# A four-layer graph attention kernel: preparing each layer in pairs of blocks, with the next layer's weights and the first row factors made ready elsewhere

## The chip, the cores and the metric

The kernel runs on one core of a Trainium2 chip, in one launch. The metric is the device time of an execution in microseconds (us). Four compute engines with instruction streams of their own work here: TensorE (PE in the rows; its weight loads are PEld), VectorE (DVE), ScalarE (ACT) and GpSimd (POOL). SyncE (SP) does nothing but issue transfers, and ScalarE and GpSimd issue some too. Engines meet only at semaphores.

## The reference, cut to what matters

Each of four layers normalises the rows of `x` (4096 rows of 256 values), attends over a dense 0/1 adjacency matrix `adj` (4096 x 4096) and adds the result to `x`:

```python
h = jnp.maximum(_layernorm(x, axis=-1), 0.0)
x = x + layer(h, adj)          # layers 0, 1 (two GAT stages), 2, 3

# a GAT stage (layer 0: one head, no W; layer 1: two stages of 4 heads, elu behind each)
h = jnp.einsum('nf,hfd->hnd', x, W)
f1 = jnp.einsum('hnd,hd->hn', h, a[:, :D])
f2 = jnp.einsum('hnd,hd->hn', h, a[:, D:])
e = jax.nn.leaky_relu(f1[:, :, None] + f2[:, None, :], ALPHA)
att = jax.nn.softmax(jnp.where(adj[None, :, :] > 0, e, NEG), axis=-1)
out = jnp.einsum('hnm,hmd->hnd', att, h)

# layer 2: 8 heads, a bias for each pair of rows, softmax over the other axis
curv_pair = jnp.abs(curv_feats[:, None, :] - curv_feats[None, :, :])
logits = leaky_relu(e_l[:, None, :] + e_r[None, :, :]) + gate * jnp.einsum('ijf,hf->ijh', curv_pair, Wc)

# layer 3: 4 heads, scores of exactly 0 are left out of the softmax, and
out = out + bias + inputs @ proj_w.T + proj_b
```

## The kernel before

All is fp32. `x` stays in on-chip memory for the whole run, as 32 blocks of 128 rows (`NB`). There are five stages, named l0, l1a, l1b, l2 and l3; in the rows the digit of a tile's name is dropped for l0, l2 and l3 (`l_hs`), so those are told apart by time. Each stage is two phases, `prepare` and then `attend` (`attend_pairwise` in l2). A phase is a block of five instruction streams, and all engines meet at a barrier behind it.

**prepare** works on one block of 128 rows at a time. VectorE takes the row statistics (L311) and works out `rstd` and `shift` with ScalarE's square root between (L319 to L327); ScalarE normalises a block into `rows` (L217); TensorE transposes it into PSUM (L256); VectorE copies it into `turned` (L353); TensorE multiplies it with `wcat` (L266), which holds the layer's weights and, in 2 columns per head, the weights folded with the two attention vectors (L341, L343, at the start of the phase, when the weights have landed). Layer 0 has no weights and multiplies with an identity matrix loaded from memory. ScalarE copies the product into `hs` (the values) and `ij` (the two terms per head, L228, L230). VectorE adds up the values of four blocks at a time into `vparts` (L374). The transposed block of layer 3 is also multiplied with `proj_w` (L271) and added to `x`, and its bias is added to all of `x` in one instruction (L389).

Behind the last block stands a tail: VectorE's maximum `pm` of the terms (L390), GpSimd's all-reduce `M` of it over the partitions, exponentials on ScalarE (`q`, `knee`, `fi`), the rest of the value sums (`vsum`, L414), VectorE's scaling of the values by `q` in four quarters (L420), and SyncE's writes to DRAM: four of `aux` (the scaled values, a quarter each, L175), and `irow` (the row factors `fi`, transposed by TensorE, L181). SyncE waits until they have landed before the barrier.

**attend** takes 4 tiles of 1024 rows (`it`), and in each the 32 blocks of the other index. ScalarE's queue first loads the row factors of the tile, broadcast to all partitions (`rowf`, L540, 2 MB; layer 3 also `raw`, L543); SyncE loads a tile of the transposed adjacency and one of `aux` for each block into a ring of 4 (8 in l0); VectorE makes the weights `w` from both (L654); TensorE contracts them with the values (L770, L781 in l0). In layer 3 ScalarE first makes `edges` from `raw` and the adjacency tile (L555, L558). `attend_pairwise` builds pair biases by TensorE (L1192) and weights by VectorE (L1091), with tiles of 512 rows. Its phase is preceded in prepare by bounds on the curvature terms (L425 to L447), which stand in VectorE's stream behind the tail's first operations.

The order on each engine is that of the code; nothing is scheduled by a planner.

Of the kernel before, what the change touches and what calls it, by code (L numbers as in the profile page):

```python
# [17 lines left out]
F32 = mybir.dt.float32  # L18
# [22 lines left out]
UN = 8  # L41
# [26 lines left out]
def prepare(nc, sem, ps, keep, layer):  # L68

    name, nh, d, src, norm = layer["name"], layer["nh"], layer["d"], layer["src"], layer["norm"]
    C = F + 2 * nh
    proj = layer.get("proj")
    x, mean_v, ident, ones = keep["x"], keep["mean_v"], keep["ident"], keep["ones"]
# [16 lines left out]

    def values(t):
        return t[:, :, 0:CA].rearrange("p b (h e) -> p b h e", e=e)[:, :, :, 0:d]
    FK = max(1, nh * NB // P)
    FR = min(P, nh * NB)
    with ExitStack() as ctx:
        def sb(what, shape):
            return ctx.enter_context(nc.sbuf_tensor(f"{name}_{what}", shape, F32))
        hs = sb("hs", [P, NB, CX])  # L100
        ij = sb("ij", [P, NB, 2 * nh])
        wcat = sb("wcat", [P, KC, C])
        vecs = sb("vecs", [P, 2, F])
# [7 lines left out]
        top = sb("top", [P, 1])  # L111
        shifted = sb("shifted", [P, NB, nh])
        vparts = sb("vparts", [P, NB // 4, CA])
        vsum = sb("vsum", [P, CA])
        fi = sb("fi", [P, nh, NB])
        fit = sb("fit", [P, 2 * FK, P])
        if proj:
            wproj = sb("wproj", [P, KC, F])
            pbias = sb("pbias", [P, 2, F])
        if pair:  # L120
# [9 lines left out]
            wrow = sb("wrow", [P, nh, NF])  # L130
# [1278 lines left out]
```

## Time and profile before

| | |
|---|---|
| median of 3 runs | 6036.51 us (6036.51 to 6038.87) |
| the profiled execution | 6037.49 us, span 6035.8 us |
| PE busy | 5474.0 us (91%) |
| DVE busy | 5204.7 us (86%) |
| ACT busy | 3426.9 us (57%) |
| granted TensorE clock, mean of the span | 0.960 |

The shares are means over ten phases with different limits: in the attention of l0, l1a and l1b TensorE hardly pauses, in that of l2 VectorE. The five prepare phases with the way to the first contraction behind each take 558.9 us of the span together, and in those TensorE is busy for 253.55 us. "PEclk" is the clock granted to TensorE in a stretch, in parts of 2.4 GHz (0.50 is the lower of its two levels, 1.2 GHz, throughout).

### The profile page before, as it was taken

Reading aid. Unit: us, or ns where it says so; the run is one execution under the profiler, and the core shown is the slowest. Engines: PE = TensorE matmul, PEld = TensorE weight load, DVE = VectorE, ACT = ScalarE, POOL = GpSimd, SP = SyncE. Lnnn points to the kernel's source line nnn. Section 1 sums busy time; section 2 is a strip of 40 time slices with the busy share of each in tenths; the row PEclk is TensorE's granted clock in tenths of the full one; section 3 lists DMA queues with packets and bytes.
Section 4 is the critical chain, followed back from the end, with each engine's and each line's share of the span. In section 5 each row is a group of like instructions: output and inputs, shape, how many; then the busy total and the mean of one; then the engine's idle time right before and its main releaser. Section 6 shows DMA issues by size and latency. Waiting matters only on the chain. (4 is left out here: it accounts for less than half of the span.)

```text
span 6035.8 us, 107142 instructions
## 1 busy us (share of the span) xinstructions
PE 5474.0 (91%) x37907; PEld 3085.3 (51%) x37907; DVE 5204.7 (86%) x5897; ACT 3426.9 (57%) x6128; POOL 25.9 (0%) x50
## 2 busy tenths in 40 slices
PE   5998699998799996699999999999999997599997
PEld 3444322223222222588888888888888886122222
DVE  6766688886788886699999999999999996799997
ACT  2001211112111112698989899898989894588886
POOL 0000000000000000000000000000000000000000
PEclk8999899998899998899999999999999998799999
DMA  4553465553556554544445454544444441443433
GB/s 139 186 187 121 155 215 207 205 190 120 201 197 233 206 190 127 83 56 66 64 59 69 52 77 55 73 56 72 56 72 55 60 53 48 164 128 107 129 101 100
DMA packets 403817, 714.14 MB, mean 118 GB/s; under 512 B 35793, under 2 KB 311857, under 8 KB 395313
## 3 DMA queue, kind: packets, MB, share of 16 engines
q1 hardware_dynamic: 387674, 602.30, 42.1%
q0 software_dynamic: 5760, 71.31, 3.0%
q10 hardware_dynamic: 10176, 37.75, 1.9%
q8 instruction: 132, 2.16, 0.2%
q14 instruction: 75, 0.61, 0.0%
HBM read 609.56 MB, written 101.68 MB: 118 GB/s over the span
## 5 line engine op out<-in xcount | busy, mean ns | idle before, releaser
L1192 PE MATMUL ps<-pair_coef,l_att_diff 121*128 121x128 f32 x16384 | 1917.1, 278 | 37.9 <-DMA l_att_diff<-krow 25.9
L1192 PEld LDWEIGHTS ps<-pair_coef,l_att_diff 121*128 121x128 f32 x16384 | 1867.3, 193 | 142.6 <-ACT x L1007 80.3
L1091 DVE SCALAR_TENSOR_TENSOR x<-l_att_rowf,j_part,x 128x512 f32<-128x512 f32 x2048 | 1378.8, 744 | 70.6 <-ACT x L1007 70.1
L997 ACT ACTIVATE l_att_diff<-pair_cj,pair_ci 96x256 f32 (+1 forms) x3328 | 1432.7, 502 | 0.0
L1007 ACT ACTIVATE x<-ps 128x1024 f32<-128x1024 f32 x1024 | 1037.3, 1013 | 262.1 <-PE ps L1192 261.7
L1101 DVE TENSOR_TENSOR l_att_wsum<-l_att_wsum,x 128x3072 f32<-128x3072 f32 x248 | 830.6, 3349 | 0.0
L654 DVE SCALAR_TENSOR_TENSOR l1a_att_w<-l1a_att_rowf,j_part,l1a_att_adj 128x1024 f32<-128x1024 f32 x512 | 621.5, 1279 | 96.0 <-PE ps L748 51.6
L654 DVE SCALAR_TENSOR_TENSOR l1b_att_w<-l1b_att_rowf,j_part,l1b_att_adj 128x1024 f32<-128x1024 f32 x512 | 621.7, 1279 | 91.4 <-PE ps L748 56.0
L654 DVE SCALAR_TENSOR_TENSOR l_att_w<-l_att_rowf,j_part,l_att_edges 128x1024 f32<-128x1024 f32 x512 | 623.6, 1280 | 16.8 <-DVE l_att_edges L647 11.9
L770 PE MATMUL ps<-l_att_w,l_att_aux 128*64 128x512 f32 x2048 | 500.3, 613 | 116.6 <-DVE l_att_w L654 113.6
L558 ACT ACTIVATE l_att_edges<-l_att_raw,j_part 128x1024 int8<-128x1024 f32 x512 | 548.0, 1152 | 93.2 <-DVE l_att_w L654 93.2
L770 PE MATMUL ps<-l1b_att_w,l1b_att_aux 128*64 128x512 f32 x2048 | 481.4, 611 | 65.6 <-DVE l1b_att_w L654 63.0
L770 PE MATMUL ps<-l1a_att_w,l1a_att_aux 128*64 128x512 f32 x2048 | 480.6, 610 | 62.6 <-DVE l1a_att_w L654 60.0
L781 PE MATMUL ps<-l_att_w,l_att_aux 128*128 128x512 f32 x1024 | 444.8, 595 | 29.4 <-DVE l_att_w L654 26.7
L770 PEld LDWEIGHTS ps<-l_att_w,l_att_aux 128*64 128x64 f32 x2048 | 127.6, 138 | 481.2 <-DVE l_att_w L654 318.1
L770 PEld LDWEIGHTS ps<-l1b_att_w,l1b_att_aux 128*64 128x64 f32 x2048 | 137.6, 139 | 396.8 <-issue 223.7
L770 PEld LDWEIGHTS ps<-l1a_att_w,l1a_att_aux 128*64 128x64 f32 x2048 | 137.3, 139 | 392.8 <-issue 223.2
L781 PEld LDWEIGHTS ps<-l_att_w,l_att_aux 128*128 128x128 f32 x1024 | 194.2, 191 | 271.5 <-issue 235.9
L549 ACT ACTIVATE l1a_att_arows<-l1a_att_arows 128x4096 f32<-128x4096 int32 x16 | 57.9, 3617 | 440.4 <-DMA l1a_att_arows<-adj_dram 386.5
L549 ACT ACTIVATE l1b_att_arows<-l1b_att_arows 128x4096 f32<-128x4096 int32 x16 | 57.9, 3616 | 438.6 <-DMA l1b_att_arows<-adj_dram 384.9
L602 ACT COPY l_att_ot<-ps 128x512 f32<-128x512 f32 x48 | 24.3, 611 | 446.5 <-PEq L826 446.5
L1207 PE MATMUL ps<-x,l_att_aux 128*32 128x512 f32 x2048 | 256.3, 599 | 0.0
(245 smaller groups left out, 3980.0 us busy)
## 6 DMA issues: line engine op xcount, KB each, us to landing
l_att_adj<-adj_t_dram SPq DMA_DIRECT2D x256, 512.0 KB, 3.5
l1a_att_adj<-adj_t_dram SPq DMA_DIRECT2D x128, 512.0 KB, 3.8
l1b_att_adj<-adj_t_dram SPq DMA_DIRECT2D x128, 512.0 KB, 3.9
l_att_diff<-less SPq DMA_DIRECT2D x128, 512.0 KB
l1a_att_arows<-adj_dram SPq DMA_DIRECT2D x16, 2048.0 KB, 9.4
less<-l1a_att_arows POOLq DMA_DIRECT2D x16, 2048.0 KB, 7.9
l1b_att_arows<-adj_dram SPq DMA_DIRECT2D x16, 2048.0 KB, 9.3
less<-l1b_att_arows POOLq DMA_DIRECT2D x16, 2048.0 KB, 7.8
```

Source lines behind the costliest of these rows:

```text
L549: act.add(arows[:].bitcast(F32), arows[:], -1.0).then_inc(s_rc, 1)
L558: act.activation(edges[:, k % 2, h, :], raw[:, it % 2, h, :], ACT.Sign, bias=raw_fj[:, bass.ds(t * UN + k, 1), h]).then_inc(s_sign, 1)
L602: act.copy(ot[:, c, :], ps[:, c, :]).then_inc(s_ev, 1)
L654: dve.scalar_tensor_tensor(w[:, (k * nh + h) % 8, :], rowf[:, it % 2, h, :], knee[:, bass.ds(t * UN + k, 1), h], edge[:, h, :] if nonzero ...
L770: pe.matmul(ps[64 * e:64 * e + 64, 2 * pair + c, :], a[:, 64 * h:64 * h + 64], w[:, (k * nh + h) % 8, c * BANK:(c + 1) * BANK], start=star ...
L781: ins = pe.matmul(ps[:, 2 * half + c, :], a[:, half * P:(half + 1) * P], w[:, k, c * BANK:(c + 1) * BANK], start=start, stop=False, skip_g ...
L997: ins = act.activation(diff[0:KD, e, g, :], columns, ACT.Relu, bias=ci[:, col:col + 1])
L1007: act.activation(w[:, k % 2, :, c * P:(c + 1) * P].rearrange("p h (g i) -> p g h i", i=R), ps[:, 2 * (c % 2):2 * (c % 2) + 2, :].rearrange ...
L1091: dve.scalar_tensor_tensor(rows, rowf[:, it % 2, h, :], knee[:, bass.ds(t * TJ + k, 1), h], rows, ALU.max, ALU.mult).then_inc(s_w, 1)
L1101: dve.tensor_tensor(wsum[:], wsum[:], summed, ALU.add).then_inc(s_ws, 1)
L1192: ins = pe.matmul(ps[:, 2 * (c % 2) + g // 4, col:col + P], diff[0:KM, e, c * CG + g, (k % 2) * P:(k % 2 + 1) * P], coef[:, it % 2, c * CG ...
L1207: pe.matmul(ps[row:row + 32, OUT + half, :], aux[k % AR][:, (d + 1) * h:(d + 1) * h + d], w[:, k % 2, h, :], start=start, stop=False, skip ...
```

## The change

prepare works on pairs of blocks (`NQ` = 16), and its loops are written out. A pair is transposed into one PSUM bank and copied in one instruction (128x512, L394 of the kernel after); its products go to two banks and are kept by one ScalarE copy (128x528, L214); `ij` is gone. ScalarE may normalise three pairs ahead (`LEAD`). In l0 the normalised rows are written straight into `hs`, and its products have 2 columns. The statistics of the first 8 blocks are taken in the attention before, those of the others in prepare, 8 blocks at once: ahead of the first copy, and behind the copies of pairs 2 and 6. The weights of l1a, l1b and l2 are loaded and folded in the attention before, into tiles that outlive the phases; those of l3 still in prepare. The bias of l3 is added pair by pair, and l2's curvature work stands in the loop behind the copies of pairs 3 and 9. TensorE sums the value parts by products with ones, so two of VectorE's sums and `vsum` are gone.

TensorE broadcasts the first tile's row factors (a column of `fi`, repeated as stationary matrix, times the identity), ScalarE copies the banks into `rowf`, and the first load of `rowf` is gone. `irow` is written from ScalarE's queue behind that. The first ring of adjacency tiles is loaded during prepare. SyncE no longer waits in prepare for the writes: in attend it waits for one quarter of `aux` at a time, ScalarE waits for `irow`, and the adjacency and value tiles have semaphores of their own (TensorE waits for the values).

```diff
+            def normalise(b):
+                out = hs[:, b, 0:F] if plain else rows[:, b // 2 % (LEAD + 1), b % 2, :]
...
+            def keep_projected(k):
+                act.wait_ge(s_p, k + 1)
+                act.copy(hs[:, 2 * k:2 * k + 2, :], ps[:, 2 + 2 * (k % 2):4 + 2 * (k % 2), 0:C]).then_inc(s_hs, 1)
...
+            if nonzero:
+                keep_broadcast(raw, 0)
             act.wait_ge(s_dq, 1)
+            act.wait_ge(s_rows, 1)
+            act.activation(fi[:], fi[:], ACT.Exp, bias=top[:, 0:1]).then_inc(s_fi, 1)
             if not pair:
                 act.activation(q, shifted[:], ACT.Exp, scale=SLOPE).then_inc(s_q, 1)
...
+            keep_broadcast(rowf, nh * BW if nonzero else 0)
...
+            turn_rows(0)
+            if plain or proj:
+                pe.wait_ge(s_wcat, 1)
+            for k in range(1, NQ):
+                turn_rows(k)
+                project(k - 1)
+            project(NQ - 1)
...
+                for t in range(LAST):
+                    pe.matmul(ps[:, 7, 0:F], ones, vparts[:, t, :], start=t == 0, stop=False, skip_group_check=True)
+                for b in range(4 * LAST, NB):
+                    ins = pe.matmul(ps[:, 7, 0:F], ones, hs[:, b, 0:F], start=False, stop=b == NB - 1, skip_group_check=True)
...
+            def broadcast(columns, first):
+                for h in range(nh):
+                    for c in range(BW):
+                        n = first + h * BW + c
+                        at_least(pe, s_be, n - RINGS + 1)
+                        for i in range(BANK // P):
+                            b = c * (BANK // P) + i
+                            ins = pe.matmul(ps[:, n % RINGS, i * P:(i + 1) * P], columns[:, h, b:b + 1].broadcast_to([P, P]),
+                                            ident[:], start=True, stop=True)
...
+            if fresh:
+                fresh_stats(0)
+            elif norm:
+                rstds(0)
+            ready_weights()
+            if norm:
+                fresh_stats(1)
+            for k in range(NQ):
+                copy_turned(k)
+                if norm and k in (2, 6):
+                    fresh_stats(2 + k // 4)
...
+                if mean and k % 2 == 0 and k >= 4:
+                    sum_values(k // 2 - 2)
...
+                if pair and k == 3:
+                    curvature_bounds()
+                if pair and k == 9:
+                    curvature_rows()
```

In attend and attend_pairwise:

```diff
-            rows_in(0)
+            act.wait_ge(s_irow, layer["irow_dmas"] * 16)
...
+            for t in range(NT):
+                sp.wait_ge(s_aux[t], 16)
+                for k in range(UN):
+                    tile_in(0, t, k)
+                if t == NT - 1 and "next" in layer:
+                    weights_in(sp, keep, layer["next"], s_nw)
...
+                if layer["stats"] and it == 0:
+                    dve.wait_ge(s_out, it * TB + r + 1)
+                    for e in range(2):
+                        dve.bn_stats(keep["st"][:, it * IB + 2 * r + e, :], rows[:, e, :]).then_inc(s_st, 1)
...
+                if not more and "next" in layer:
+                    dve.wait_ge(s_nw, 16 * KC + 32)
+                    fold_vectors(dve, link, keep, layer["next"], tmp)
```

Three places in the instruction streams follow; a name such as `l1a_turned<-ps` is a tile written from a tile read. VectorE in the prepare phase of l1a, around the first copies, before:

```order
L343 TENSOR_REDUCE l1a_wcat<-l1a_wtmp 128x2x4
L353 COPY l1a_turned<-ps 128x256 x2
L311 BN_STATS l1a_st<-x 128x6 x6
L353 COPY l1a_turned<-ps 128x256
L311 BN_STATS l1a_st<-x 128x6 x6
L353 COPY l1a_turned<-ps 128x256
L311 BN_STATS l1a_st<-x 128x6 x6
L353 COPY l1a_turned<-ps 128x256
L311 BN_STATS l1a_st<-x 128x6 x6
L319 TENSOR_TENSOR l1a_sm<-l1a_st 128x24
```

and after:

```order
L369 SCALAR_TENSOR_TENSOR l1a_sm<-l1a_sm 128x8
L394 COPY l1a_turned<-ps 128x512 x3
L376 BN_STATS st<-x 128x6 x8
L361 TENSOR_TENSOR l1a_sm<-st 128x8
L362 TENSOR_TENSOR l1a_sm<-st 128x8
L363 TENSOR_TENSOR l1a_sm<-l1a_sm 128x8
L364 TENSOR_TENSOR l1a_sm<-st 128x8
L365 SCALAR_TENSOR_TENSOR l1a_sm<-l1a_sm 128x8
L366 TENSOR_SCALAR l1a_sm<-l1a_sm 128x8
L368 RECIPROCAL l1a_sm<-l1a_sm 128x8
L369 SCALAR_TENSOR_TENSOR l1a_sm<-l1a_sm 128x8
L394 COPY l1a_turned<-ps 128x512 x2
```

The copies are twice as wide and half as many, and the statistics (BN_STATS) stand in runs of 8, each with its own chain of small operations behind it (L361 to L369); the folding of the weights (L343) is gone from here.

TensorE at the end of l1a's prepare phase and into its attention (the two branches are the phase boundary), before:

```order
L256 MATMUL ps<-ident,l1a_rows 128x128 x2
L266 MATMUL ps<-l1a_wcat,l1a_turned 128x264 x4
L288 MATMUL ps<-ident,l1a_fi 128x128
L297 MATMUL ps<-l1a_vsum,ones 128x256
L97 UNCONDITIONAL_BRANCH
L737 UNCONDITIONAL_BRANCH
L770 MATMUL ps<-l1a_att_w,l1a_att_aux 64x512 x8
L748 MATMUL ps<-l1a_att_w,l1a_att_aux 32x512 x8
```

and after:

```order
L275 MATMUL ps<-ident,l1a_rows 128x128 x4
L291 MATMUL ps<-wcat,l1a_turned 128x264 x8
L314 MATMUL ps<-l1a_vparts,one_cols 128x256 x7
L316 MATMUL ps<-l1a_hs,one_cols 128x256 x4
L327 MATMUL ps<-ident,l1a_fi 128x128 x32
L342 MATMUL ps<-ident,l1a_fi 128x128
L104 UNCONDITIONAL_BRANCH
L813 UNCONDITIONAL_BRANCH
L847 MATMUL ps<-l1a_att_w,l1a_att_aux 64x512 x8
L824 MATMUL ps<-l1a_att_w,l1a_att_aux 32x512 x8
```

Between the last projections and the transpose of `fi` (L288, now L342) stand 11 products for the value mean and 32 for the row factors, and the product with `vsum` is gone.

ScalarE from the last projections of l3 into its attention, before:

```order
L228 COPY l_hs<-ps 128x256
L230 COPY l_ij<-ps 128x8
L243 ACT_TABLE_LOAD
L243 ACTIVATE j_part<-l_shifted 128x32x4
L244 ACTIVATE j_part<-l_shifted,l_top 128x32x4
L246 ACTIVATE l_fi<-l_fi,l_top 128x128
L97 UNCONDITIONAL_BRANCH
L537 UNCONDITIONAL_BRANCH
L540 DMA l_att_rowf<-irow 128x4x1024
L543 DMA l_att_raw<-raw_row 128x4x1024
L555 CAST l_att_adj<-l_att_adj 128x1024
L558 ACTIVATE l_att_edges<-l_att_raw,j_part 128x1024 x4
```

and after:

```order
L214 COPY l_hs<-ps 128x528 x4
L238 ACT_TABLE_LOAD
L238 ACTIVATE l_warm<-l_top 128x1
L246 COPY l_own_raw<-ps 128x512 x8
L252 ACTIVATE l_fi<-l_fi,l_top 128x128
L254 ACTIVATE j_part<-l_shifted 128x32x4
L255 ACTIVATE j_part<-l_shifted,l_top 128x32x4
L246 COPY l_own_rowf<-ps 128x512 x8
L264 DMA raw_row<-l_fit 128x128
L264 DMA irow<-l_fit 128x128
L104 UNCONDITIONAL_BRANCH
L606 UNCONDITIONAL_BRANCH
```

Ahead of the exponentials now stand 8 copies of the raw row terms, which wait for TensorE's broadcast, and behind them 8 of the row factors and the two writes; the loads of `rowf` and `raw` (L540, L543) at the start of the attention are gone.

## Rows read from the trace of the kernel before

**Rows 1.** Stretches: us, busy of PE, PEld, DVE, ACT, POOL; PEclk, DMA share, GB/s.
```profile
16.80:77.00 60.20, 45.31 (x192) 32.38 (x192) 38.27 (x87) 32.01 (x100) 0.00 (x0) 0.94 0.02 5
77.00:113.00 36.00, 1.67 (x4) 0.66 (x4) 18.59 (x17) 1.88 (x4) 0.37 (x1) 0.55 0.61 175
594.30:656.10 61.80, 45.63 (x192) 32.00 (x192) 40.80 (x90) 32.20 (x100) 0.00 (x0) 0.85 0.04 9
656.10:696.40 40.30, 1.71 (x5) 0.69 (x5) 20.40 (x18) 2.23 (x4) 0.38 (x1) 0.56 0.65 229
1475.30:1526.30 51.00, 41.28 (x192) 29.81 (x192) 26.43 (x42) 24.33 (x95) 0.00 (x0) 0.89 0.03 10
1526.30:1566.10 39.80, 1.72 (x5) 0.71 (x5) 20.42 (x18) 0.95 (x3) 0.37 (x1) 0.56 0.65 223
2351.80:2430.00 78.20, 46.24 (x192) 31.40 (x192) 41.00 (x91) 32.51 (x99) 0.00 (x0) 0.77 0.59 136
2430.00:2480.90 50.90, 3.05 (x8) 1.51 (x9) 29.13 (x42) 13.19 (x30) 0.77 (x2) 0.52 0.60 95
5047.00:5138.30 91.30, 65.98 (x320) 55.28 (x320) 50.70 (x119) 34.17 (x100) 0.00 (x0) 0.87 0.10 31
5138.30:5187.70 49.40, 0.96 (x4) 0.38 (x4) 14.79 (x18) 10.11 (x12) 0.42 (x1) 0.50 0.66 227
```

**Rows 2.** Timeline of VectorE in l1a's prepare and tail (start us, us).
```profile
594.30 3.89 DVE L311 BATCH_NORM_STATS2 l1a_st<-x  x8 [1.60 <-PEq L1285]
...
656.11 0.38 DVE L390 TENSOR_REDUCE l1a_pm<-l1a_ij 128x4 f32<-128x128 f32 x1 [1.83 <-ACT l1a_ij L230]
...
656.55 3.68 DVE L374 TENSOR_REDUCE l1a_vparts<-l1a_hs 128x256 f32<-128x1024 f32 x2
...
661.02 3.59 DVE L414 TENSOR_REDUCE l1a_vsum<-l1a_vparts 128x256 f32<-128x2048 f32 x1
...
664.66 8.90 DVE L420 TENSOR_TENSOR l1a_hs<-l1a_hs,j_part 128x2048 f32<-128x2048 f32 x4
...
693.86 7.26 DVE L654 SCALAR_TENSOR_TENSOR l1a_att_w<-l1a_att_rowf,j_part,l1a_att_adj 128x1024 f32<-128x1024 f32 x6 [19.77 <-DMA l1a_att_rowf<-irowl1a]
```

**Rows 3.** Timeline of ScalarE and SyncE in the same stretch.
```profile
600.13 1.59 ACT L217 ACTIVATE l1a_rows<-x,l1a_sm 128x256 f32<-128x256 f32 x3 [0.47 <-DVE l1a_sm L327]
...
666.98 6.98 SPq L175 DMA_DIRECT2D auxl1a<-l1a_hs  x4
...
674.00 1.67 SPq L181 DMA_DIRECT2D irowl1a<-l1a_fit  x1
```

**Rows 4.** DMA issues: KB each, median us from issue to landing.
```profile
irowl1a<-l1a_fit SPq DMA_DIRECT2D x1, 64.0 KB, 7.3
...
l_att_rowf<-irow ACTq DMA_DIRECT2D x8, 256.0 KB, 14.5
```

**Rows 5.** Timeline of TensorE, in l0's attention and l1b's prepare.
```profile
231.74 1.84 PE L793 MATMUL ps<-ident,l_att_ot 128*128 128x4 f32 x16
...
1482.99 2.02 PE L266 MATMUL ps<-l1b_wcat,l1b_turned 128*128 128x264 f32 x4
...
1488.12 1.06 PE L266 MATMUL ps<-l1b_wcat,l1b_turned 128*128 128x264 f32 x4
...
1489.23 1.06 PE L266 MATMUL ps<-l1b_wcat,l1b_turned 128*128 128x264 f32 x4
```

**Rows 6.** Lines view: a VectorE copy of 128x512 (busy, mean ns).
```profile
L1108 DVE COPY l_att_ot<-ps 128x512 f32<-128x512 f32 x16 | 10.2, 677 | 1.7 <-PEq L1264 1.7
```

**Rows 7.** Timelines of VectorE and ScalarE in l2 and l3.
```profile
2435.44 1.76 DVE L438 TENSOR_TENSOR l_prod<-l_far,l_gw 128x1536 f32<-128x1536 f32 x1
...
5056.69 0.69 DVE L341 TENSOR_TENSOR l_wtmp<-l_wcat,l_vecs 128x512 f32<-128x512 f32 x1 [3.87 <-DMA l_pbias<-pb_dram]
...
5129.54 8.69 DVE L389 TENSOR_TENSOR x<-x,l_pbias 128x8192 f32<-128x8192 f32 x1
...
5178.54 1.04 ACT L555 CAST l_att_adj<-l_att_adj 128x1024 int8<-128x1024 int32 x1 [37.25 <-DMA l_att_raw<-raw_row]
```

More of the change, by code:

```diff
@@ L295, in _ @@
-            if layer["mean"]:
-                pe.wait_ge(s_vs, 1)
-                pe.matmul(ps[:, 6, 0:CA], ones[:], vsum[:], start=True, stop=True).then_inc(s_vm, 1)
+                ins.then_inc(s_p, 1)
+            turn_rows(0)
[5 more added lines that the diff above has]
+            project(NQ - 1)
+            pe.wait_ge(s_hs, 1 if plain else NQ)
+            if proj:
+                pe.wait_ge(s_xa, NQ)
@@ new lines, in _ @@
+            link(dve.tensor_tensor(fi[:].rearrange("p h b -> p b h"), fi_raw, all_M, ALU.add))
+            dve.tensor_scalar(fi[:], fi[:], 0.0, -POS, ALU.max, ALU.mult).then_inc(s_rows, 1)
+            if pair:
+                dve.wait_ge(s_dq, 1)
+                dve.scalar_tensor_tensor(b3[1], shifted[:], SLOPE, b3[2], ALU.mult, ALU.subtract).then_inc(s_rt, 1)
+            else:
+                dve.wait_ge(s_q, 1)
+                dve.tensor_copy(hs[:, :, F:CX], q).then_inc(s_scaled, 1)
+                for k in range(PARTS):
+                    if mean and k == PARTS - 1:
+                        dve.wait_ge(s_vm, 1)
+                    part = slice(k * BP, (k + 1) * BP)
+                    block_values = values(hs[:, part, :])
+                    dve.tensor_tensor(block_values, block_values,
+                                      q[:, part, :].unsqueeze(3).broadcast_to([P, BP, nh, d]),
+                                      ALU.mult).then_inc(s_scaled, 1)
@@ L1138, in add_means @@
                 ins.then_inc(s_xa, 1)
+                if it < IB // IB2:
+                    dve.wait_ge(s_xa, it + 1)
+                    for b in range(IB2):
+                        dve.bn_stats(keep["st"][:, it * IB2 + b, :], xr[:, b, :]).then_inc(s_st, 1)
             dve.wait_ge(s_neg, 1)
@@ new lines, in build @@
+        l1 = [dict(name=name, nh=4, d=64, w=w, jvec=av[1], ivec=av[0], norm=name == "l1a", stats=name == "l1b", elu=True, mean=True,
+                   aux=dram("aux" + name, [NB, P, F + 4]), irow=dram("irow" + name, [4, N]),
+                   mask={"adj": a["adj"], "less_1": less_1, "first": 0 if name == "l1a" else NB // 2})
+              for name, w, av in (("l1a", w1a, a["a1"]), ("l1b", w1b, a["a2"]))]
+        l2 = dict(name="l2", nh=8, d=32, src=x, norm=True, w=a["w2"], jvec=a["ar2"], ivec=a["al2"],
+                  aux=dram("aux2", [NB, P, F]), irow=dram("irow2", [8, N]), elu=False, mean=True)
@@ L1353, in build @@
         if "3" in layers:
[L1354 to L1358 removed]
+            gat(l3, "l3")
         s_o = ctx.enter_context(nc.semaphore("out_written"))
```

627 lines of the change are left out of this document (312 added, 315 removed).

## The prediction

> **What bounds the kernel now.** I read the page's busy shares first, then busy time by stretch. TensorE is busy 91% of the span, but the change leaves the attention loops, where it earns that share, nearly as they are. What it touches is ten stretches: prepare of each stage, from its first operation to `pm`, and a tail from `pm` to the first contraction. They are 558.9 us together, and the reader is to see two things in their rows [rows 1]. In prepare (first of each pair) TensorE is busy for 45 of 60 to 78 us, 66 of 91 in l3, and VectorE for 26 to 51: nothing is full, each waits for another. In the tails TensorE is busy for 1 to 3 us of 36 to 51. A tail is one chain. In l1a, from T = 656.11, VectorE does two sums, `vsum`, and the scaling in four quarters until 673.56 [rows 2]; SyncE issues `irow` at 674.0 [rows 3], which lands 7.3 us later at 681.3 [rows 4]; then comes the barrier, then ScalarE's 2 MB `rowf` load, and VectorE, which waits for that, makes its first weight at 693.86 [rows 2].
>
> **Prepare, before to after.** A pair costs TensorE 2.22 us: blocks follow 1.11 apart (1488.12 to 1489.23), twice, and the same products took 2.02 instead of 1.06 when the engine had just begun [rows 5]. Eight statistics take 3.88, and behind them a chain with ScalarE's root takes about 2.0 (598.2 to the first normalised row at 600.13) [rows 2, 3]. A copy of 128x512 takes 0.68 [rows 6]; a value sum takes 3.68/2 = 1.84, where I take 1.93 for slower ones in the loop [rows 2].
> - l0 takes all statistics in prepare, and its products shrink to 2 columns, so VectorE's list is the bound: 4 x 5.9 + 16 x 0.68 + 7 x 1.93 = 48. From 16.8 that is 65, and three waits at the start make it 68, against 77.
> - l1a: chain 2.0 and the second eight 5.9 put the first copy at 602.3. Two more eights, eight copies, two sums and 4.5 of waiting for the third copy end at about 628; TensorE is dry in the last of these stops and has 9 pairs left, 20 us. With 2 for the slow level and 3 for sums and the last keep: 653, against 656.1. The gain is small because statistics now stop the copies in runs of 5.9, where they stood between them in runs of six.
> - l1b has no norm, and weights no longer come in front: 1475.3 + 1 + 16 x 2.22 + 2.5 slow start + 4.3 for sums and `pm` = 1518.6, against 1526.3.
> - l2: as l1a's 58.7, 1.7 for wider ends, 7.5 for curvature. That has four operations of 1.76 [rows 7], and some ten small ones for which I take 2.5; TensorE runs on through about 2 of it. 2420, against 2430.
> - l3: weights land at 5056.7 as before [rows 7], folding 2.8, bias 0.4, second eight 5.9: first copy 5066. Its TensorE has 320 records where 192 stand in the others [rows 1], the four more of a block at 0.215 (256 columns at the pace of rows 5), so a pair is 2.22 + 1.72 = 3.94, and 16 make 63. With 3.5 for start and end: 5132.7, against 5138.3. The 8.69 us of bias addition [rows 7] goes into the pairs: 16 x 0.7 on VectorE, hidden under TensorE's 3.94 each; without that cover it would cost 11.
>
> The gains are 9 + 3 + 7.7 + 10 + 5.6 = **35.3**.
>
> **The tails.** T is `pm`, and all times count from it.
> - l1a, l1b, l0. Two sums and `vsum` go (7.3 us of VectorE), and what they hid comes out: the all-reduce of `pm` and the exponentials of `fi` and `q`. In l1a `M` was there within the 4.1 us of `pm` and sums [rows 2], so the bounds are 0 and 4; I take 0.6 for it and 1.6 for the other small operations: scaling starts at T+3.2 (8.55 before), with quarters done at T+5.4 to T+12.1. TensorE meanwhile does 11 products for the mean (22 records x 0.225 = 5.0) and 8 banks of broadcasts. A broadcast has a new stationary matrix for every 128 columns; the nearest row with that is L793, 16 records in 1.84 us [rows 5], so 8 records are 0.92 and 8 banks 7.4: T+12.5. ScalarE copies behind that, `fi` is transposed, and the barrier is over at T+15.8. Adjacency tiles are there. What comes last is the value tiles: they stand behind four 1 MB writes in SyncE's queue. Before, from the first quarter's issue at 666.98 to the landing of what was queued last at 681.3, 14.4 us passed [rows 3, 4]. T+5.4+14.4 = T+19.8, plus 1.7 for the tile itself: contraction at **T+21.5**, against 36.0, 40.3 and 39.8. So writes stay in the path though nobody waits for their last quarter; bounds are T+17 (writes finish behind one another as they are issued) and T+25. l0 has two banks and the same writes.
> - l2 has its values written during prepare. Prepare ends at T+25.5 (26.6 before: SyncE's 8 small writes of shifts are issued as before), and from there 24.3 passed [rows 1]. In those a 2 MB load of `rowf`, 14.5 us to landing [rows 4], shared the queues with the first `diff` tiles. Bounds of its removal are 0 and 18 us; I take 7, half of 14.5: T+42.8, against 50.9.
> - l3: raw broadcasts and copies come ahead of the exponentials in ScalarE's stream and hold `q` until T+9.9, so VectorE scales from T+10.2 to T+19.1, later than the T+2.6 of before. `irow` is issued at T+20.3, lands at about T+24, and from ScalarE's first cast to the first contraction 9.1 pass (5178.54 to 5187.7) [rows 1, 7]: T+34, against 49.4.
>
> The gains are 14.5 + 18.8 + 18.3 + 8.1 + 15.4 = **75.1**.
>
> **What comes back.** 8 statistics in the attentions of l0, l1b and l2 are 3.88 each; they can hide in a TensorE-bound loop (0) or all show (11.6); I take 9, since they stand in the end of a tile, where TensorE waits for VectorE. Folding moves 2.8 us into the last tile of l0, l1a and l1b, under contractions that are still to come; uncovered it costs 8.4. For tiles behind the first that come late I allow 1 per stage, 5, chosen (0 to 10). Sum: 35.3 + 75.1 - 9 - 5 = 96.4 off the profiled execution's own 6037.49 (1 us over the median, inside the runs' spread): **5941**.
>
> **A rule against the change.** In the tails TensorE's granted clock was 0.50 to 0.56, and in prepare 0.77 to 0.94 [rows 1]; 0.50 is its lower level, 1.2 GHz throughout. The price of that is in the first product of a stage, 2.02 against 1.06 [rows 5]. The sum above has the upper level from a pair or two on. The Trainium skill ("TensorE: Matmul & The Clock Gate", section "HAM oscillation — how this bites in real kernels") says that a TensorE which stops for its supplier between bursts keeps being put back to the slow clock, and begins each burst there. By that rule the stops of 5.9 us, three to a prepare, and the waits of the tails would cost what rivals B and C say. The trace agrees in part: 0.77 in l2's prepare, where TensorE stood longest.
>
> **Rivals.**
> - B, the tails run at the lower level: 8 banks take 15 instead of 7.4. The barrier in l0, l1a and l1b then passes the writes, +3.5 each; l2 +7.5 and l3, with 16 banks, +15: 33 more, **5974**. For it speaks 0.50 to 0.56 in the tails [rows 1]; against it, that TensorE comes out of its densest work there and now has no pause ahead of the broadcasts but the exponentials.
> - D, handover is cheaper: l2's start gives 18 instead of 7, value tiles land at T+17, and the start of prepare loses nothing. 11 + 3 x 4.5 + 7.5 = 32 less, **5909**.
> - C, slower than before: TensorE stays at the lower level through preparation and broadcasts, since every stop sends it back. Then a pair takes 4.44: 36 + 25 + 25 more in l1b, l1a and l2, 63 in l3, 19 in l0, and 33 in the tails, 201 in all: **6142**. From about half of that, 101 us, it decides the sign. Against it: prepare had stops too and was granted 0.85 to 0.94 in four of five [rows 1].
> - E, the change does nothing: the gain is given back in attention, most likely in l2, whose 256 steps (32 blocks by 8 tiles) would eat 96 if each took 0.4 us longer, for other memory for `aux` and sums: **6037**. No row speaks for it.
>
> **The numbers.** A has 63 in 100, with its own range of 5915 to 5965; B 15, D 15, C 4, E 3. The range holds A, D but for its end, and B with 10 us more: 5900 to 5985, and leaves out some 15. About 0.2% (12 us) is what a measurement can tell. A, B and D are faster by more: 0.93; E 0.03; C 0.04.
>
> **What would show it.** In the profile after, `pm` to first contraction should read 21 to 22 in l1a and l1b, with TensorE's first wait ended by a value tile, not by VectorE. Eight broadcast banks should take 7 to 8 us. l3's scaling should begin some 10 us behind `pm`. The first copies of l1a should stand ahead of one run of 8 statistics, and TensorE should have a gap there. I am wrong if PEclk stays near 0.5 in the preparations, if the writes finish sooner than 14 us, or if l2's steps change from their pace.

## The result, and the profile after

The changed kernel takes 5901.85 us (median of 4 runs, 5898.97 to 5906.44) against 6036.51 (6033.05 to 6038.87): a ratio of 0.9775, interval 0.9763 to 0.9786, 134.7 us less. Forecast were 5941 and a range from 5900 to 5985, so the sign and the range held, at its very edge, and the size was 38 us short.

The ten stretches of [rows 1] read so in the trace after (the same columns; prepare and tail of l0, l1a, l1b, l2 and l3 in turn):

```profile
16.12:69.48 53.36, 40.49 (x192) 39.23 (x192) 39.44 (x89) 18.13 (x39) 0.00 (x0) 1.00 0.22 79
69.48:92.03 22.55, 8.64 (x39) 7.24 (x39) 19.34 (x20) 3.50 (x8) 0.37 (x1) 0.80 0.83 222
574.35:625.86 51.51, 40.23 (x192) 33.32 (x192) 36.42 (x81) 27.31 (x54) 0.00 (x0) 0.87 0.13 42
625.86:647.31 21.45, 12.49 (x88) 11.54 (x88) 16.60 (x16) 7.34 (x14) 0.38 (x1) 0.89 0.69 221
1418.78:1458.04 39.26, 38.59 (x192) 32.46 (x192) 23.24 (x23) 18.86 (x47) 0.00 (x0) 0.93 0.15 54
1458.04:1479.37 21.33, 12.49 (x88) 11.54 (x88) 16.46 (x15) 5.95 (x13) 0.38 (x1) 0.91 0.70 223
2263.24:2326.04 62.80, 44.73 (x192) 35.37 (x192) 46.72 (x94) 27.52 (x54) 0.40 (x1) 0.83 0.72 159
2326.04:2369.83 43.79, 13.03 (x92) 12.07 (x93) 10.62 (x23) 18.25 (x40) 0.37 (x1) 0.69 0.52 74
4940.68:5024.57 83.89, 66.86 (x320) 57.23 (x320) 46.54 (x110) 27.53 (x54) 0.00 (x0) 0.86 0.18 62
5024.57:5059.55 34.98, 15.23 (x131) 14.67 (x131) 14.79 (x18) 20.85 (x31) 0.46 (x1) 0.80 0.44 141
```

Against [rows 1], and with what lies between the stretches (the attentions, from the first contraction to the first operation of the next stage):

| stage | prepare, before to after (forecast) | tail, before to after (forecast) | attention, before to after |
|---|---|---|---|
| l0 | 60.2 to 53.4 (51.2) | 36.0 to 22.6 (21.5) | 481.4 to 482.3 |
| l1a | 61.8 to 51.5 (58.7) | 40.3 to 21.5 (21.5) | 778.9 to 771.5 |
| l1b | 51.0 to 39.3 (43.3) | 39.8 to 21.3 (21.5) | 785.7 to 783.9 |
| l2 | 78.2 to 62.8 (68.2) | 50.9 to 43.8 (42.8) | 2566.1 to 2570.9 |
| l3 | 91.3 to 83.9 (85.7) | 49.4 to 35.0 (34) | 848.1 to 845.3 |

The span is 131.0 shorter: 72.2 in the tails (75.1 forecast), 52.4 in the preparations and the start (35.3), and 6.4 in the attentions, where the forecast had 14 coming back. Each tail is within 1.1 us of its forecast; the preparations and attentions gave 17 and 20 more. The profiled execution of the changed kernel, from which its stages are read, is the slowest of its four (5906.44), so the stages show 4.6 us less than the medians do.

### The profile page after: what moved, and what is told of

Read it like the earlier page. It is cut to its first block and busy times, and to the rows that moved or that the text cites. A ratio compares the mean times of both kernels' runs of the same rounds, so it can differ in the third digit from the quotient of the medians.

```text
span 5904.8 us, 105785 instructions
## 1 busy us (share of the span) xinstructions
PE 5513.7 (93%) x38323; PEld 3160.9 (54%) x38323; DVE 5175.9 (88%) x5866; ACT 3416.8 (58%) x5932; POOL 25.9 (0%) x50
## 5 line engine op out<-in xcount | busy, mean ns | idle before, releaser
L1166 DVE SCALAR_TENSOR_TENSOR x<-pair_rowf,j_part,x 128x512 f32<-128x512 f32 x2048 | 1379.0, 744 | 67.0 <-ACT x L1083 66.6
L1073 ACT ACTIVATE l_att_diff<-pair_cj,j_part 96x256 f32 (+1 forms) x3328 | 1433.2, 502 | 0.0
L722 DVE SCALAR_TENSOR_TENSOR l1a_att_w<-l1a_own_rowf,j_part,l1a_own_adj 128x1024 f32<-128x1024 f32 x512 | 621.6, 1278 | 73.2 <-PE ps L824 53.6
L722 DVE SCALAR_TENSOR_TENSOR l1b_att_w<-l1b_own_rowf,j_part,l1b_own_adj 128x1024 f32<-128x1024 f32 x512 | 621.5, 1279 | 72.5 <-PE ps L824 53.4
L722 DVE SCALAR_TENSOR_TENSOR l_att_w<-l_own_rowf,j_part,l_att_edges 128x1024 f32<-128x1024 f32 x512 | 623.6, 1279 | 16.2 <-DVE l_att_edges L715 10.8
L627 ACT ACTIVATE l_att_edges<-l_own_raw,j_part 128x1024 int8<-128x1024 f32 x512 | 548.1, 1153 | 93.6 <-DVE l_att_w L722 93.6
L1287 PE MATMUL ps<-x,vecs 128*32 128x512 f32 x4096 | 508.9, 598 | 0.0
```

Source lines behind the costliest of these rows:

```text
L627: act.activation(edges[:, k % 2, h, :], raw[:, it % 2, h, :], ACT.Sign, bias=raw_fj[:, bass.ds(t * UN + k, 1), h]).then_inc(s_sign, 1)
L722: dve.scalar_tensor_tensor(w[:, (k * nh + h) % 8, :], rowf[:, it % 2, h, :], knee[:, bass.ds(t * UN + k, 1), h], edge[:, h, :] if nonzero ...
L1073: ins = act.activation(diff[0:KD, e, g, :], columns, ACT.Relu, bias=ci[:, col:col + 1])
L1166: dve.scalar_tensor_tensor(rows, rowf[:, it % 2, h, :], knee[:, bass.ds(t * TJ + k, 1), h], rows, ALU.max, ALU.mult).then_inc(s_w, 1)
L1287: pe.matmul(ps[row:row + 32, OUT + half, :], aux[k % AR][:, d * h:d * h + d], w[:, k % 2, h, :], start=start, stop=False, skip_group_check ...
```

## The experiments

Each but the last two is the changed kernel with one edit; times stand against its 5901.85. Tails are from `pm` (T) to the first contraction in each run's own trace. In kernels that leave them alone l0's tail reads 22.6 to 24.0, l1a's preparation 50.3 to 53.9, l0's attention 481.9 to 482.4, l1a's 767.8 to 771.5 and l2's 2567.8 to 2570.9, so differences there count by that. The kernel before, measured again beside the edited ones, read 6036.6 to 6040.0: a difference of 4 us in the whole time says little by itself, and the stage that was edited decides.

**One wait put back.** Edit, in `weights` (and the like in `signs` of l3):
```diff
                     dve.wait_ge(s_adj[k % RING], ...)
+                    dve.wait_ge(s_val[k % RING], ...)
```


> One wait put back: VectorE (ScalarE in l3) waits for a block's value tile as well as for its adjacency tile before it makes weights, as the kernel before did with one semaphore for both. Theory: the attention of l1a got 7.4 us shorter because VectorE no longer stops for a late value tile (5.18 us at 730.92 before); then l1a's attention is 5 to 8 us longer than in the changed kernel, l1b's about 2, and the first contractions of l0, l1a and l1b come 2 to 3 us later, since the first weights then start when the first values have landed: 5901.9 + 7 + 2 + 7 = 5915 to 5920. Rival: the attentions are shorter because the ring is full at the start; then only the 7 us at the starts show, 5909, and l1a's attention keeps its 771.5 us.


Measured: 5912.63 (5911.55 to 5921.1). The tails lose what was expected (l1a 2.2, l1b 2.8, l0 up to 1.8 us), l3's another 1.5. VectorE does stop again for a late value tile, for 2.69 us in l1a, but the phase is only 1.5 longer (770.7 to 772.3, both to VectorE's first operation behind it), hardly more than its spread. The theory for l1a's attention falls.

**The load of the row factors put back.** Edit: `broadcast` and `keep_broadcast` go, and in the attentions
```diff
             act.wait_ge(s_irow, layer["irow_dmas"] * 16)
+            rows_in(0)
```


> One part undone: the first tile's row factors are not broadcast by TensorE and copied by ScalarE, but loaded from the written rows by ScalarE's queue at the start of the attention (2 MB, in l3 two of them), as before. All else of the change stays. Theory: of the 72 us that the tails gave, most is this load with its wait for the write of the rows; the rows are written some 8 us earlier without the banks, land at T+14 to T+20, the load takes 11 to 13, and the first contraction comes at T+34 to T+36 in l0, l1a, l1b: 3 x 13; l2 +5 (its first tiles share the queues with 2 MB), l3 +15: 59 more, 5961, range 5945 to 5975. Rival: the gain is in not waiting for the writes and in VectorE's shorter list; then the load costs no more than it did before without those, and the tails lose under 30: below 5932.


Measured: 5942.17 (5937.27 to 5946.78), 40 more: under the 59 expected and under its range, though over the rival's. l1a and l1b lose 13.5 and 13.6, as expected, l3 10.0 (15 expected), and l0 5.3 at most, since its load is a quarter as long (512 KB). l2 came out the other way: its tail is 39.6 with the load and 43.8 without. SyncE's queue shows why. With the broadcast (the changed kernel; start us, us):

```profile
2326.04 0.37 SPq L182 DMA_DIRECT2D aux<-l_hs  x1
2340.72 0.85 SPq L187 DMA_DIRECT2D krow<-l_boundt  x2
2341.61 5.24 SPq L189 DMA_DIRECT2D shifts<-l_boundt  x8
2349.25 0.27 SPq L981 DMA_DIRECT2D l_att_diff<-one_row_dram  x1
```

and with the load:

```profile
2355.74 0.37 SPq L182 DMA_DIRECT2D aux<-l_hs  x1
2362.38 0.84 SPq L187 DMA_DIRECT2D krow<-l_boundt  x2
2363.27 5.25 SPq L189 DMA_DIRECT2D shifts<-l_boundt  x8
2370.91 0.27 SPq L978 DMA_DIRECT2D l_att_diff<-one_row_dram  x1
```

The first row of each is at `pm`. The bounds are written at T+14.7 instead of T+6.6, because TensorE transposes them behind the broadcast, so the phase ends at T+23.2 instead of T+15.2. From there the first contraction takes 20.6 without the load and 24.4 with it: the load's removal is worth 3.8, and the order costs 8.

**The first ring of adjacency tiles loaded in the attention again.** Edit: `adj[:, k, :]` is not loaded in prepare.


> One part undone: the first ring of adjacency tiles is loaded in the attention, in SyncE's queue between the value tiles, and not during the preparation. Theory: values land last at T+21.5, and a 512 KB tile ahead of each puts 2.6 to 4 us more in front of the first contraction of l0, l1a and l1b and again of the next ones; l3 waits for ScalarE and takes 0 to 4: 5901.9 + 12 to 20, 5914 to 5922. Rival: the queue is empty by then and the tiles land together with the values; then under 5 us, 5907 or less.


Measured: 5912.45 (5909.97 to 5914.8), 10.6 more, under the expected 12 to 20: l1a 3.5, l1b 3.7, l3 3.4, l0 1.1 to 2.6 in the tails, and nothing in the attentions behind.

**Three of the four writes from another queue.** Edit: parts 1 to 3 of `aux` are issued by GpSimd.
```diff
+                for k in range(1, PARTS):
+                    pool.wait_ge(s_scaled, k + 2)
+                    pool.dma_start(layer["aux"][part]..., hs[:, part, 0:CX]).then_inc(s_aux[k], 16)
```


> One thing moved: the second to fourth quarter of the scaled values are written to DRAM from GpSimd's queue and only the first from SyncE's. Theory of the prediction: the first value tile comes last because it stands behind four 1 MB writes in one queue (14.4 us from the first quarter's issue); then with one write ahead of it the first contraction comes 3 to 6 us earlier in l0, l1a and l1b: 5885 to 5893. Rival: the writes share the 16 DMA engines whatever queue they come from, and values wait for bandwidth; then no change, 5899 to 5905, or a few us later because GpSimd's transfers are slower to issue.


Measured: 5910.31 (5905.22 to 5913.37). l1a's tail is 24.7 instead of 21.5. This does not decide the question: with writes in GpSimd's queue the phase itself ended at T+22 (T+15.3 in the changed kernel), so the value loads were issued later. The DMA view of l1a's tail, in 40 slices (busy tenths of the 16 DMA engines, then GB/s), has the same pace in the changed kernel (625 to 652 us)

```profile
DMA  0000000001999999999999999999999000959999
GB/s 0 0 0 0 0 0 0 0 0 37 336 330 334 327 333 350 348 302 356 353 310 356 350 342 342 342 339 281 253 331 318 26 23 8 340 170 413 388 437 413
```

and with the writes divided (627 to 656 us):

```profile
DMA  0000000009999899989999999971000029987899
GB/s 0 0 0 0 0 0 0 0 23 317 333 340 356 294 336 349 350 270 356 350 316 293 350 356 338 353 269 36 6 0 0 0 52 243 411 208 316 362 407 520
```

From the first write on the engines are full, at some 340 GB/s, whichever queue the writes are in. What the run does show is the first value tile's load (KB, us from issue to landing) in the changed kernel, where it is issued among the writes,

```profile
l1a_att_aux<-auxl1a SPq DMA_DIRECT2D x1, 130.0 KB, 6.1
```

and here, where it is issued when they have landed:

```profile
l1a_att_aux<-auxl1a SPq DMA_DIRECT2D x1, 130.0 KB, 2.1
```

The next run takes the load away instead.

**The first ring's values copied on the chip.** Edit, behind VectorE's scaling, with the ring allocated outside the phases and SyncE's first loads left out:
```diff
+                dve.wait_ge(s_scaled, 2)
+                dve.tensor_copy(layer["vals"][:], hs[:, 0:layer["ring"], 0:CX])
```


> One thing added: in l0, l1a, l1b and l3 the value tiles of the first ring are copied by VectorE from the scaled values on the chip, behind the scaling, and not loaded back from DRAM; later tiles as before. Theory: what ends the tails of l0, l1a and l1b is the landing of the first value tiles, which come behind 4.2 MB of writes that keep the DMA engines full (340 GB/s, busy share 0.99) until about T+18; without that load the first contraction comes at the phase boundary plus two weights: T+18 in l1a and l1b (21.4 now), T+15 in l0 (22.6). 3.5 + 3.5 + 7 = 14 less if the next tiles keep pace, 5888; if the next ring then comes late behind the same writes, half of it, 5895. Rival: the values are not what is waited for (the trace names VectorE's weights in l1a), and nothing changes or the 1 to 2 us copy adds itself: 5900 to 5907.


Measured: 5888.91 (5886.97 to 5894.01), 12.9 less. The tails are 15.4 in l0, 17.9 in l1a, 18.0 in l1b, and the attentions stay as they were. TensorE in l1a of this run goes from its last transpose to the first contraction, and by the trace waits for VectorE's weights alone:

```profile
633.30 0.33 PE L342 MATMUL ps<-ident,l1a_fi 128*128 128x128 f32 x1 [0.68 <-ACT l1a_own_rowf L246]
638.35 6.60 PE L851 MATMUL ps<-l1a_att_w,l1a_own_vals 128*64 128x512 f32 x16 [4.71 <-DVE l1a_att_w L725]
```

So the loads of the value tiles ended the tails of l0, l1a and l1b, as the prediction had it.

**A wait moved.** Edit, in the attention's ScalarE: `act.wait_ge(s_irow, ...)` stands right before `rows_in(1)`.


> One wait moved: ScalarE waits for the written row factors right before it loads the next tile's, and not at the start of the attention. Theory: in l3 ScalarE's first cast waits 8.67 us, of which 4.1 from the phase boundary on are this write's landing; nothing that the cast reads needs it. l3's tail goes from 35.0 to 31, all else stays: 5898. Rival: the cast or the signs then wait for something else that ends at the same time (the value tiles for TensorE, behind the same writes): no change, 5902.


Measured: 5896.89 (5895.88 to 5900.57), 5.0 less. l3's tail is 30.8; the first cast waits no longer for a transfer. In the changed kernel it read:

```profile
5050.34 1.04 ACT L624 CAST l_att_adj<-l_own_adj 128x1024 int8<-128x1024 int32 x1 [8.67 <-DMA irow<-l_fit]
```

and here:

```profile
5041.31 1.04 ACT L624 CAST l_att_adj<-l_own_adj 128x1024 int8<-128x1024 int32 x1 [4.46 <-DVEq L698]
```

**An order changed in l3.** Edit: `keep_broadcast(raw, 0)` stands behind the three exponentials.


> One order changed, in l3 alone: ScalarE does the exponentials of the row and column factors before it copies the eight banks of raw terms. Theory of the prediction: the copies hold the scaling until T+9.4 and with it the writes; then scaling starts at T+3, the writes are done some 6 us sooner, and the write of the row factors, on which ScalarE waits, lands 3 to 4 us sooner: l3's tail 31, 5898. Rival: TensorE's second round of banks and the transposes, which end at T+17.1 whatever the order, set the end: tail 34 to 36, no change.


Measured: 5896.71 (5894.41 to 5898.35), 5.1 less, l3's tail 30.5. The first cast still waits for `irow`, but that lands at T+21.3 instead of T+25.7. In the changed kernel, from `pm` at 5024.57,

```profile
5043.46 1.36 ACTq L264 DMA_DIRECT2D irow<-l_fit  x1
```

and here, from `pm` at 5021.49:

```profile
5038.48 1.04 ACTq L264 DMA_DIRECT2D irow<-l_fit  x1
5042.81 1.04 ACT L624 CAST l_att_adj<-l_own_adj 128x1024 int8<-128x1024 int32 x1 [5.45 <-DMA irow<-l_fit]
```

Of the 4.4 us, 1.9 are an earlier issue (T+17.0 instead of T+18.9: TensorE's second round of banks follows the first without a stop, and VectorE's copy of the transposed factors no longer stands behind a scaling that still runs), and 2.5 a shorter way to the landing (4.3 instead of 6.9), with the writes begun 6.6 us sooner. The expectation had the second alone.

**An order changed in l2.** Edit, in TensorE's stream (`turn_bounds` transposes `fi`, the shifts and the bounds; l2's broadcast gets three banks in turn instead of seven):
```diff
             pe.wait_ge(s_fi, 1)
+            if pair:
+                turn_bounds()
             broadcast(fi, nh * BW if nonzero else 0)
```


> One order changed, in l2 alone: TensorE transposes row factors, shifts and bounds before it broadcasts the row factors (which then use three banks in turn), not behind. Theory: in the changed kernel the broadcast stands ahead of the transposes, so SyncE's writes of bounds and shifts start 8 us later (T+14.7) than where the row factors are loaded (T+6.6), and the phase ends at T+23.2 instead of T+15.2; what the load's removal gave (20.6 from the phase boundary to the first contraction, 24.4 with the load) was lost there. Then the phase ends at about T+16 and the first contraction comes at T+36 to T+37: 7 less, 5895. Rival: the broadcast's copies on ScalarE, which end at T+13, or the writes' landing keep the boundary: at most 2 less.


Measured: 5893.48 (5889.2 to 5895.85), 8.4 less. The tail is 36.0; the phase ends at T+15.2 in this trace.

**Statistics of 24 blocks in the attentions.** Edit: `it < NIT - 1` for `it == 0` at the statistics in attend, likewise in l2, and in prepare one chain over 24 blocks and `fresh_stats` of the last 8 behind copy 6.


> One move doubled and more: the attentions of l0, l1b and l2 take the statistics of 24 blocks (three of four tiles), not of 8; prepare works out their factors in one chain and takes the last 8 behind the copy of pair 6. Theory: a run of 8 with its chain stops VectorE for 4.6 us in prepare, and in the attention it is nearly free (l0's got 1.0 longer with 8 of them, l1b's not at all, l2's 4.8): l1a's prepare 51.5 to 44, l2's 62.8 to 55, l3's 83.9 to 79, against 2, 0 to 2 and up to 9 more in the attentions: 5902 - 19 + 8 = 5891. Rival, the prediction's term: each statistic shows where it stands, 0.34 us and more, 48 of them 17 to 23 us: no gain, 5900 to 5906.


Measured: 5908.13 (5906.99 to 5915.6), 6.3 more. The theory falls on both sides. The attentions got longer by 4.0 in l0 and 3.7 in l2 (l1b's reads 786.5; among the other edited kernels it ranges from 779.1 to 785.2). The preparations gave back 2.9 in l1a, 6.1 in l3 and 0.3 in l2, where VectorE now stands still, since its curvature work waits in the loop for small loads that SyncE issued behind a 4 MB write of `x`:

```profile
2277.55 0.69 DVE L396 COPY l_turned<-ps 128x512 f32<-128x512 f32 x1 [1.58 <-PE ps L277]
2285.50 0.26 DVE L416 TENSOR_SCALAR l_far<-l_curv 128x192 f32<-128x192 f32 x1 [7.26 <-DMA l_gate<-gate_dram]
```

**All statistics in prepare.** Edit: `fresh=True` for l1a, l2 and l3, and no statistics in the attentions.


> One part undone: all statistics are taken in prepare, those of the first 8 blocks ahead of the first copy; none in the attentions. Theory: three preparations lose a run of 2.7 us before the first normalised row can be made (the chain of 1.9 is there either way): 2.7 in l1a and l2, 0 to 3 in l3 (it waits for weights), and the attentions give back about 1 in l0, 0 in l1b and 3 to 5 in l2: 5901.9 + 7 - 5, 5900 to 5908. Rival, the prediction's term: 9 come back from the attentions: 5895 to 5900.


Measured: 5901.51 (5899.02 to 5902.62): no change. l1a's prepare is 4.9 longer, 2.6 over the longest of the kernels that leave it alone (2.7 expected); l2's and l3's are the same, and the attentions of l0 and l2 are 1.3 and 4.4 shorter, 0.9 and 1.3 under the lowest of the others. Moving 8 statistics was a trade without gain.

**The kernel before, profiled again.**


> The kernel before, profiled once more, for the lengths of its stages. In its first profile l1a's attention took 778.9 us, 7.4 more than in the changed kernel, and neither the joint wait nor the missing prefetch nor the load of the row factors brought that back (772.3, 769.9, 772.5). Theory: it belongs to the kernel before as a whole (its stop at 730.92 comes back in the same place), and l1a's attention is 777 to 780 again, l1b's 784 to 787. Rival: it is a difference from execution to execution, as l1b's 779.5 to 783.9 among the changed kernels suggest: 770 to 775 this time, or l1b's is off by 4 or more.


One execution, 6035.37. l1a's attention is 779.9, l1b's 784.2, l2's 2566.6. The 778.9 of l1a is the kernel's own.

**Four edits together** (values on the chip, the wait moved, l3's and l2's orders).


> The four edits that helped alone, together: values of the first ring copied on the chip, the wait for the written row factors moved behind the first block, the exponentials of l3 ahead of the raw copies, and l2's transposes ahead of the broadcast. Theory: they lie in different tails and add up, but for the two of l3, which take the same wait away: l0 15.4, l1a and l1b 18, l2 36, l3 29 to 31 from the maximum to the first contraction, 7.5 + 3.5 + 3.3 + 7.7 + 5 = 27 less: 5875, range 5868 to 5882. Rival: what is released early runs into the same writes (the second ring's values stand behind them), and the attentions give back part: 5882 to 5890.


Measured: 5873.22 (5868.93 to 5876.03, 5 runs), a ratio of 0.9726 to the kernel before (0.9713 to 0.9739), 28.6 under the changed kernel. Tails: 15.4, 17.9, 18.0, 36.2 and 28.5.

## Why the prediction was right, and where it was not

**The tails** were right, and by their mechanism. The timeline of l1a's tail shows TensorE's broadcast, SyncE's writes, the last of ScalarE's copies, and, behind the phase boundary, the value loads and VectorE's first weights:

```profile
630.73 7.31 PE L327 MATMUL ps<-ident,l1a_fi 128*128 128x128 f32 x64
...
630.77 6.98 SPq L182 DMA_DIRECT2D auxl1a<-l1a_hs  x4
...
638.08 0.59 ACT L246 COPY l1a_own_rowf<-ps 128x512 f32<-128x512 f32 x1 [0.31 <-PE ps L327]
...
641.18 2.58 SPq L591 DMA_DIRECT2D l1a_att_aux<-auxl1a  x3
641.22 9.66 DVE L722 SCALAR_TENSOR_TENSOR l1a_att_w<-l1a_own_rowf,j_part,l1a_own_adj 128x1024 f32<-128x1024 f32 x8 [1.85 <-PEq L816]
```

The eight banks took 7.31 (7.4 forecast), scaling began at T+2.6 (T+3.2), the phase ended at T+15.3 (T+15.8), and the values came last: in l1b TensorE's wait is put down to them.

```profile
1479.37 5.13 PE L847 MATMUL ps<-l1b_att_w,l1b_att_aux 128*64 128x512 f32 x16 [8.14 <-DMA l1b_att_aux<-auxl1b]
```

In l1a the same wait is put down to the weights, 6.1 us after those were begun; but the first value tile, issued at T+15.3, landed 6.1 later, and the run without its load (17.9) shows that it was the tile.

The sum T+21.5 came out closer than its terms, which is luck. From the first quarter's issue (T+4.9, where T+5.4 was forecast) to the landing of the fourth write 16.2 us passed (14.4 forecast), and the tile landed 0.3 behind that (1.7 forecast). The fourth write, issued at 637.37, and a transfer that ran among the writes (its kind, count, MB, share of 16 engines) read:

```profile
auxl1a<-l1a_hs SPq DMA_DIRECT2D x1, 1040.0 KB, 9.6
q8 instruction: 1, 0.02, 0.4%
```

A transfer's semaphore counts sixteen parts. Of the fourth write fifteen are in by T+19.6, 14.7 us behind the first issue, and the last at T+21.1; of the value tile fifteen by T+19.9 and the last at T+21.4. The second row, 16 KB of the program's own code, is carried from T+5.4 to T+6.9, and the lag of one part is there from the first write on. In l1b the code comes from T+9.5 on, and the lag from the second write on; in l1a of the run with the load of the row factors no code comes there, and the fourth write's last part is 0.03 behind the fifteenth. So some 1.5 us of l1a's tail go with the loading of code; no run tests it. Nor is it shown whether the tile waited for its place behind the writes in one queue or for the engines, which 4.2 MB at 340 GB/s keep full for some 12 us, since the run meant to part the two did not.

In l3 two terms cancelled as well: `irow` was issued at T+18.9 (T+20.3 forecast) and landed at T+25.7 (T+24). Its scaling began at T+9.4 (T+10.2); the prediction saw that order but put no price on it, which is 4.5 us. Rival B is out: the tails of l1a and l1b ran at 0.89 and 0.91, and the banks took 7.31 us in l1a and in l2, as at the upper level.

**l2's tail** was right to 1.0, by errors that nearly cancelled: the load's removal is worth 3.8 (7 was taken, bounds 0 and 18), and the phase ended 2.3 earlier than the forecast T+25.5. The broadcast's place ahead of the transposes cost 8, which the prediction's T+25.5 took over from the kernel before without asking what that boundary waits for now.

**The preparations** gained 17 more than forecast, with the start. The first cause is a mis-sized term: eight statistics were priced at 3.88, from a place where a loop holds one; written out they take 2.71 (and in the kernel before, behind its first copies, six took 2.04):

```profile
576.13 2.71 DVE L376 BATCH_NORM_STATS2 st<-x 128x6 f32<-128x256 f32 x8
...
580.66 0.68 DVE L394 COPY l1a_turned<-ps 128x512 f32<-128x512 f32 x1
```

That is 1.2 for each run of 8: 3.5 of the 7.2 us in l1a, and 3.5 in l2, most of 1.8 in l3. In l1a the first copy came 6.3 behind the start (8.0 forecast), the third run and its sum ended at 29 (34), and the rest took 22.4 (25). Part of that is this one trace: over the ten kernels that leave it alone the stage reads 50.3 to 51.9 in five, with a granted clock of 0.86 to 0.89, and 53.7 to 53.9 in the other five, with 0.81 to 0.82 (the last section has the rows). The second cause is the allowance for starts and ends: l1b took 3.7 us over its sixteen pairs of 2.22, where 7.8 had been put. Two steps went the other way. l2 is 11.3 over l1a, with 9.2 forecast for curvature and ends, among it a wait of 1.29 for small loads behind the write of `x`. And l0's step failed: VectorE's list (39.4 us busy) was not its bound; TensorE, which the prediction left out there because its products shrink to 2 columns, was, at 2.45 a pair:

```profile
55.08 1.09 PE L275 MATMUL ps<-ident,l_hs 128*128 128x128 f32 x4
55.96 1.71 PE L289 MATMUL ps<-wcat,l_turned 128*128 128x2 f32 x8
57.53 1.09 PE L275 MATMUL ps<-ident,l_hs 128*128 128x128 f32 x4
```

**What comes back.** 9 for the statistics is at the upper end of what was seen: without them l0 and l2 are 1.3 and 4.4 shorter, and l1b by at most 4.8, and by the spread of these stages 2 in all would fit too. What the prediction missed is that moving them gains nothing either. The folding does not show: l0's, l1a's and l1b's attentions are no longer than before but for 0.9 in l0. The 5 for late tiles had the wrong sign in l1a: its attention is 7.4 shorter, and the kernel before shows its length twice. Neither the joint wait (772.3 to VectorE's next operation, against 770.7), nor the ring loaded late (769.9), nor the load of the row factors (772.5) brings it back alone. Its cause stays open; that two or three of them together do it was not tried.

Of the cases, A held by its mechanism in the tails, but its own range began at 5915. The time lies by D's 5909, and not for D's reasons: l2's start gave 3.8 and not 18, and the values landed at T+21.4 and not T+17. What failed are the prices of the statistics and of what comes back. C, the lower level through all preparations, is seen in l0 alone (below), and E not at all. Of the prediction's signs of being wrong, the low pace came in l0's preparation alone; the writes took 16.2 us, and l2's attention is within 5 us of before.

## What to carry to other kernels

A tail is worked out well by one chain of durations from the trace before, engine by engine in stream order; ask at its end what each boundary waits for now, and not what it took before, and check the terms even where the sum is right. Where a transfer only brings back what an engine already holds, a copy on the chip of the first few tiles took 3.3 to 7.1 us off a tail here, and waits that guard the next load should stand at that load. Price an instruction from rows that are issued as it will be: a loop's 0.49 us is not the 0.34 of the same instruction written out.

## What the runs showed of the hardware

In l0's preparation four transposes take 1.09 us, where they take 0.60 in l1a (row below), and eight records of products with 2 columns take 1.71, hardly less than the 1.95 of eight with 264.

```profile
587.45 0.60 PE L275 MATMUL ps<-ident,l1a_rows 128*128 128x128 f32 x4
587.89 1.95 PE L291 MATMUL ps<-wcat,l1a_turned 128*128 128x264 f32 x8
```

The durations say half pace, and yet the granted clock of the stretch reads 1.00. It does so from the start of the trace, here in a stretch (columns as in [rows 1]) in which TensorE has not begun:

```profile
10.00:16.00 6.00, 0.00 (x0) 0.00 (x0) 0.00 (x0) 0.00 (x0) 0.00 (x0) 1.00 0.89 278
```

The first entry of a clock in the trace stands at 72.7 us (29.1 in the kernel before), so the 1.00 ahead of it, which also went into the 0.94 of l0 in [rows 1], is no reading; go by durations there. In the kernel before, with products of 258 columns, the pace rose within the stage (first two rows, four records each); after, with 2 columns, it stayed low until the value sums of 256 columns behind the loop (last two rows, 14 records and 8).

```profile
26.83 1.92 PE L266 MATMUL ps<-l_wcat,l_turned 128*128 128x258 f32 x4
30.12 1.04 PE L266 MATMUL ps<-l_wcat,l_turned 128*128 128x258 f32 x4
...
69.50 4.84 PE L314 MATMUL ps<-l_vparts,one_cols 128*128 128x256 f32 x14 [0.31 <-ACT l_hs L233]
74.18 1.89 PE L316 MATMUL ps<-l_hs,one_cols 128*128 128x256 f32 x8
```

That the narrow products kept it low is not tested.

Behind a stop the pace came out both ways. In l1a's preparation TensorE stood 1.47 us for a copy and went on at its pace. Behind a later stop, of 3.26 us, it fell back:

```profile
604.15 2.93 PE L291 MATMUL ps<-wcat,l1a_turned 128*128 128x264 f32 x8 [3.26 <-DVE l1a_turned L394]
606.88 1.06 PE L275 MATMUL ps<-ident,l1a_rows 128*128 128x128 f32 x4
607.73 2.36 PE L291 MATMUL ps<-wcat,l1a_turned 128*128 128x264 f32 x8
```

In the run with one wait moved, whose l1a is the same code, the same stop left it alone:

```profile
605.71 2.05 PE L291 MATMUL ps<-wcat,l1a_turned 128*128 128x264 f32 x8 [3.26 <-DVE l1a_turned L394]
```

That run's l1a preparation is 50.3 us, the changed kernel's 51.5. The Trainium skill ("TensorE: Matmul & The Clock Gate", section "HAM oscillation — how this bites in real kernels") has a TensorE that waits long enough for its supplier put back to the slow clock, so that the next burst begins there. The traces agree for the stop of 3.26 us in one of these two runs, and not in the other.

Four 1 MB writes from SyncE's queue moved at about 340 GB/s, and so they did with three of them in GpSimd's queue. But there the phase ended 6.7 us later: GpSimd passed the boundary 0.2 us behind the landing of its last write (T+20.6), where SyncE's writes were still under way when the phase ended at T+15.3.
